# Softmax attention: maxima read from four banks, exponentials from two, rows normalised on GpSimd, one value product a step

## The edit

The maxima go over two banks at a time (two matmuls of 512 keys, one reduction of 1024), in two buffers of two banks: four banks. Reductions fall from 64 to 32 for each key head, and the step that joined the halves is gone. The scores go to two buffers of one bank, with one exponential of 512 columns for each head. The value product of the step before is made whole, 512 columns wide, between the second and the third score block. The normalisation goes from ScalarE (eight activations of 128 columns with scale and shift) to GpSimd (a multiplication over 1024 columns and two additions over 512), right behind its scales.

```diff
-MAX_PER_STEP = 2 * MAXES // MAX_HALF
+MAX_PER_STEP = MAXES // MAX_HALF
-        ps_s = ps("b_ps_s", [P, 2, 2 * HALF])
-        ps_m = ps("b_ps_m", [P, 2, HALF])
+        ps_s = ps("b_ps_s", [P, 2, HALF])
+        ps_m = ps("b_ps_m", [P, 2, PX])
...
+            def normalise(m, k):      # on GpSimd; gone from ScalarE
...
+                rows = xn[k][:].rearrange("p (t c) -> p t c", c=P)
+                pool.wait_ge(rstd_done[k], 4 * m + 4)
+                nc.gpsimd.tensor_tensor(rows, T[:, ds(m * PX, PX)].rearrange("p (t c) -> p t c", c=P),
+                                        by_tile(rstd[k][:]), ALU.mult).then_inc(scaled[k], 1)
+                pool.wait_ge(scaled[k], m + 1)
+                for half in range(2):
+                    tiles = slice(half * TILES // 2, (half + 1) * TILES // 2)
+                    nc.gpsimd.tensor_tensor(rows[:, tiles], rows[:, tiles], by_tile(shift[k][:, tiles]), ALU.add
+                                            ).then_inc(xn_done[k], 1)
...
             def reduce_unit(m, kv, u):
-                nc.vector.tensor_reduce(half_max[:, kv, u // 2, u % 2:u % 2 + 1], ps_m[:, u % 2, :], AX.X,
-                                        ALU.max).then_inc(m_free, 1)
+                nc.vector.tensor_reduce(maxes[:, kv, u:u + 1], ps_m[:, u % 2], AX.X, ALU.max).then_inc(m_free, 1)
...
-                        for pair in range(2):
+                        for j in range(GROUP):
+                            act.wait_ge(s_ready, GROUP * (STEPS * n + s) + j + 1)
                             positive(act, pv_done, STEPS * n + s - 1)
+                            nc.scalar.activation(probs[:, s % 2, j * HALF:(j + 1) * HALF], ps_s[:, j % 2], ACT.Exp
+                                                 ).then_inc(exp_done, 1)
...
-                    for pair in range(2 if steps and s < STEPS else 0):
-                        for unit in between[:1]:
-                            max_unit(*unit)
-                        del between[:1]
-                        scores(n, s, parity, pair)
-                    for part in range(2 if steps and s else 0):
-                        for unit in between[:1]:
-                            max_unit(*unit)
-                        del between[:1]
-                        products(n, s - 1, parity, part)
+                    for j in range(GROUP):
+                        if steps and s < STEPS:
+                            scores(n, s, parity, j)     # waits for exponential j - 2
+                        if j % 2 == 0:
+                            for unit in between[:1]:
+                                max_unit(*unit)         # two matmuls
+                            del between[:1]
+                        if j == 1 and steps and s:
+                            products(n, s - 1, parity)  # four matmuls of 512 columns
```

More of the change, by code:

```diff
@@ L542 @@
 MAX_HALF = 16
-MAX_PER_STEP = 2 * MAXES // MAX_HALF
-STATS_AT, NORM_AT = 26, 29
-STATS2_AT, NORM2_AT = 10, 13
+MAX_PER_STEP = MAXES // MAX_HALF
+STATS_AT = 26
+STATS2_AT = 10
 GATE_AT = 20
@@ L583, in attention_stage @@
         vs = sb("b_vs", [P, 2, TILES, KV, 2 * DK])
-        half_max = sb("b_halfmax", [P, KV, MAXES, 2])
-        maxes = sb("b_maxes", [P, MAXES])
+        maxes = sb("b_maxes", [P, KV, MAXES])
         m_parts = sb("b_mparts", [MAXES, 3, P], BF16)
@@ L628, in attention_stage @@
         rstd_done = [sem(f"b_rstd_done{k}") for k in range(2)]
+        scaled = [sem(f"b_scaled{k}") for k in range(2)]
         xn_done = [sem(f"b_xn_done{k}") for k in range(2)]
@@ L642, in attention_stage @@
         m_free = sem("b_m_free")
-        maxes_done = sem("b_maxes_done")
         mp_step = sem("b_mp_step")
@@ L727, in max_units @@
                 image, first, last = n, STEPS + s - MAX_FROM, STEPS + s - MAX_FROM
-            return [(image, i // (2 * MAXES), i % (2 * MAXES))
+            return [(image, i // MAXES, i % MAXES)
                     for i in range(first * MAX_PER_STEP, (last + 1) * MAX_PER_STEP)]
@@ L812, in scales @@
                 wait_apart(pool, mv_done[k], m + 1, passed)
-                positive(pool, xn_done[k], TILES * m)
+                positive(pool, xn_done[k], 2 * m)
                 nc.gpsimd.tensor_tensor(rstd[k][:], mv[k][:, :, 1], eps[:], ALU.add).then_inc(rstd_done[k], 1)
@@ L820, in scales, with by_tile @@
                 nc.gpsimd.tensor_tensor(shift[k][:], zero[:], shift[k][:], ALU.subtract).then_inc(rstd_done[k], 1)
+            def normalise(m, k):
+                positive(pool, xn_used[k], m)
+                if k:
+                    positive(pool, scattered, 2 * TILES * 16 * m)
+                def by_tile(x):
+                    return x.rearrange("p (t a) -> p t a", a=1).broadcast_to([P, x.shape[1], P])
+                rows = xn[k][:].rearrange("p (t c) -> p t c", c=P)
[7 more added lines that the diff above has]
+                                            ).then_inc(xn_done[k], 1)
             def part_three(dst, rows, m, k, half):
@@ L858, in scatter @@
                 pool.wait_ge(slot_done, m + 1)
-                wait_apart(pool, xn_done[1], TILES * (m + 1), passed)
+                wait_apart(pool, xn_done[1], 2 * (m + 1), passed)
                 for k in range(2):
@@ L870, in body @@
                     scales(0, 0)
+                    normalise(0, 0)
                 if prepare:
@@ L876, in body @@
                     scales(n - 1, 1)
+                    normalise(n - 1, 1)
                     count_earlier(n - 1)
@@ L880, in body @@
                     scales(n + 2, 0)
+                    normalise(n + 2, 0)
                 if finish:
@@ L896, in statistics @@
                 last.then_inc(stats_done[k], 1)
-                positive(dve, xn_done[k], TILES * m)
+                positive(dve, xn_done[k], 2 * m)
                 wait_apart(dve, stats_done[k], m + 1, passed)
@@ L917, in reduce_unit @@
             def reduce_unit(m, kv, u):
-                wait_at = m * (4 * MAXES) + kv * 2 * MAXES + u
-                dve.wait_ge(m_ready, wait_at + 1)
-                nc.vector.tensor_reduce(half_max[:, kv, u // 2, u % 2:u % 2 + 1], ps_m[:, u % 2, :], AX.X,
-                                        ALU.max).then_inc(m_free, 1)
+                dve.wait_ge(m_ready, (2 * m + kv) * MAXES + u + 1)
+                nc.vector.tensor_reduce(maxes[:, kv, u:u + 1], ps_m[:, u % 2], AX.X, ALU.max).then_inc(m_free, 1)
             def out_of(n, g):
@@ L1020, in minus_maxima @@
                 nc.vector.tensor_copy(m_parts[:, 2, :], m_rest2[:]).then_inc(mp_step, 1)
[L1022 to L1026, removed]
             def read_out(n, name):
@@ L1050, in body @@
                     units = max_units(n, s)
-                    for unit in units[:2]:
+                    for unit in units[:1]:
                         reduce_unit(*unit)
@@ L1054, in body @@
                         read_out(n, name)
-                    for unit in units[2:]:
+                    for unit in units[1:]:
                         reduce_unit(*unit)
@@ L1064, in body @@
                         slots_of(n - 1)
[L1065 to L1068, removed]
                     if steps and s and s % TILES == 0:
@@ L1085, in evacuate @@
                 nc.scalar.activation(dst, ps_x[:], ACT.Copy).then_inc(x_free, 1)
[L1087 to L1097, removed]
             def part_one(dst, rows, m, k, half, n, name, scale):
@@ L1135, in body @@
                 m = n + 1
-                if isinstance(n, int) and n < 0:
-                    normalise(0, 0, 0)
-                    normalise(0, 0, 1)
                 for s in range(STEPS):
@@ L1141, in body @@
                         read_out(n, name, 1 - parity)
-                    for at, there, image, k in ((NORM_AT, norm_ahead(n), n + 2, 0), (NORM2_AT, finish, n - 1, 1)):
-                        if there and s in (at, at + 1):
-                            normalise(image, k, s - at)
                     if s == FINISH_FILLS["logits"] + 2 and finish:
@@ L1148, in body @@
                     if steps:
-                        for pair in range(2):
-                            v = 2 * s + pair
-                            act.wait_ge(s_ready, 2 * STEPS * n + v + 1)
+                        for j in range(GROUP):
+                            act.wait_ge(s_ready, GROUP * (STEPS * n + s) + j + 1)
                             positive(act, pv_done, STEPS * n + s - 1)
-                            nc.scalar.activation(
-                                probs[:, s % 2, pair * 2 * HALF:(pair + 1) * 2 * HALF], ps_s[:, pair, :],
-                                ACT.Exp).then_inc(exp_done, 1)
+                            nc.scalar.activation(probs[:, s % 2, j * HALF:(j + 1) * HALF], ps_s[:, j % 2], ACT.Exp
+                                                 ).then_inc(exp_done, 1)
             act.wait_ge(const, 11)
@@ L1166, in transposes @@
             def transposes(n, m, k, name, half):
-                pe.wait_ge(xn_done[k], TILES * m + 4 * (half + 1))
```

(35 more changed lines are left out.)

## What the kernel has to compute

```python
def _L2_attn_ref(x, Wq, Wk, Wv, Wo):          # x: layer-normalised tokens
    q = (x @ Wq).reshape(b, s, N_HEADS, D_K)   # 8 heads of 16
    kk = (x @ Wk).reshape(b, s, N_KV, D_K)     # 2 key heads
    v = (x @ Wv).reshape(b, s, N_KV, D_K)
    q = q.reshape(b, s, N_KV, N_GROUPS, D_K)
    scores = jnp.einsum('bqkgd,btkd->bkgqt', q, kk) * inv_sqrt_dk
    attn = jax.nn.softmax(scores, axis=-1)
    out = jnp.einsum('bkgqt,btkd->bqkgd', attn, v).reshape(b, s, D_MODEL)
    return out @ Wo
t = t + _L2_attn_ref(_ln_t(t), ...)
t = t + _L2_ffn_ref(_ln_t(t), ...)             # normalised a second time
```

## Baseline

| what | value |
|---|---|
| median of 3 runs | 4922.97 us (4919.22 to 4936.47) |
| the profiled execution's own time | 4930.85 us |
| its span in the trace | 4929.1 us |
| mean granted TensorE clock | 0.931 |
| PE / DVE / ACT / POOL busy | 4184.6 / 3393.4 / 2106.6 / 2027.9 us |
| from 1000 to 2200 us, PE / DVE / ACT / POOL busy | 1106.5 / 1003.8 / 690.9 / 262.8 us |
| exponentials in those 1200 us (64 an image) | 602, mean 1019 ns |
| half products: matmul instructions, mean | 8192, 401 ns |
| GpSimd tensor by tensor, 128x512 f32 (another stage) | 1352 ns |

### Its profile

One profiled execution on the slowest core, in us unless ns is written; L12 is line 12 of the kernel. 1 busy time (PEld: TensorE's weight loads), 2 busy tenths in 40 slices (PEclk: granted clock), 3 DMA queues, 4 the chain that ended last, 5 costly groups with the idle time before them and its releaser, 6 DMA issues. The chain is left out here.

```text
span 4929.1 us, 79718 instructions
## 1 busy us (share of the span) xinstructions
PE 4184.6 (85%) x24362; PEld 2101.7 (43%) x24362; DVE 3393.4 (69%) x7602; ACT 2106.6 (43%) x3100; POOL 2027.9 (41%) x2141
## 2 busy tenths in 40 slices
PE   1538999999999999999669936888888879999999
PEld 0112333333333333333258823444544445666665
DVE  6838888888888888888356655565556546666665
ACT  1023555555555555555557721222222223333333
POOL 0310022222222222221245536777777745666665
PEclk9967999999999999999889967999999988999999
DMA  1971111111111111111033310000000000000000
GB/s 71 383 239 25 26 34 34 35 35 35 34 32 29 31 31 35 28 34 34 14 115 104 103 41 18 24 25 23 26 18 26 26 19 25 22 17 21 21 21 17
DMA packets 132999, 237.93 MB, mean 48 GB/s; under 512 B 27632, under 2 KB 32952, under 8 KB 132600
## 3 DMA queue, kind: packets, MB, share of 16 engines
q1 hardware_dynamic: 115736, 200.51, 15.2%
q0 software_dynamic: 16384, 33.59, 2.3%
q10 hardware_dynamic: 576, 0.02, 0.0%
HBM read 89.74 MB, written 144.31 MB: 47 GB/s over the span
## 5 line engine op out<-in xcount | busy, mean ns | idle before, releaser
L920 DVE TENSOR_REDUCE b_halfmax<-b_ps_m 128x1 f32<-128x512 f32 x2048 | 1341.5, 685 | 299.3 <-PE b_ps_m L1185 292.8
L1153 ACT ACTIVATE b_probs<-b_ps_s 128x1024 f32<-128x1024 f32 x1024 | 993.5, 1019 | 622.3 <-PE b_ps_s L1197 616.4
L1185 PE MATMUL b_ps_m<-b_ks,b_qs 96*128 96x512 bf16 x2048 | 827.1, 405 | 175.4 <-DVE b_halfmax L920 132.1
L1895 POOL TENSOR_TENSOR e_act_lo<-e_act,e_act_hi 128x512 fp32r<-128x512 f32 x384 | 519.0, 1352 | 360.3 <-DVE e_act_hi L1824 360.3
L1212 PE MATMUL b_ps_o<-b_probs,b_vs 128*32 128x256 f32 x8192 | 664.2, 401 | 0.6 <-ACT b_probs L1153 0.6
L1197 PE MATMUL b_ps_s<-b_qs,b_ks 99*128 99x512 bf16 x2048 | 633.5, 392 | 3.6 <-ACT b_probs L1153 3.2
L1185 PEld LDWEIGHTS b_ps_m<-b_ks,b_qs 96*128 96x128 bf16 x2048 | 203.1, 99 | 798.8 <-DVE b_halfmax L920 600.1
L2089 ACT ACTIVATE e_act<-e_ps_h,e_bias 128x512 f32<-128x512 f32 x384 | 263.8, 687 | 530.5 <-PE e_ps_h L2143 527.6
L1992 DVE TENSOR_TENSOR e_act<-e_act,e_ps_g 128x512 f32<-128x512 f32 x384 | 262.8, 684 | 303.7 <-ACT e_act L2089 284.8
L2517 POOL TENSOR_TENSOR d_q_wide<-d_raw,d_tab_q 128x512 f32<-128x512 f32 x256 | 319.4, 1268 | 50.6 <-ACT d_raw L2840 50.6
L2678 DVE TENSOR_TENSOR d_inner<-d_ps_s,d_decay 128x512 f32<-128x512 f32 x256 | 175.2, 684 | 237.5 <-PE d_ps_s L2947 237.3
(11 more groups left out here) (431 smaller groups left out, 7377.6 us busy)
## 6 DMA issues: line engine op xcount, KB each, us to landing
slots_out<-nothing SPq DMA_DIRECT2D x17, 4096.0 KB, 29.9
b_qs<-b_q_parts SPq DMA_DIRECT2D x96, 256.0 KB, 9.4
c_xin<-slots_in SPq DMA_DIRECT2D x71, 256.0 KB, 2.6
slots_out<-c_y_out SPq DMA_DIRECT2D x71, 256.0 KB, 2.0
b_q_parts<-b_qparts SPq DMA_DIRECT2D x16, 768.0 KB, 3.6
a_x<-in_x_dram SPq DMA_DIRECT2D x8, 1024.0 KB, 10.2
normalised_t<-d_xT SPq DMA_DIRECT2D x16, 512.0 KB, 2.6
e_xb<-normalised_t SPq DMA_DIRECT2D x32, 256.0 KB, 2.9
```

The lines of the kernel that those rows point to most:

```text
L920: nc.vector.tensor_reduce(half_max[:, kv, u // 2, u % 2:u % 2 + 1], ps_m[:, u % 2, :], AX.X, ALU.max).then_inc(m_free, 1)
L1153: nc.scalar.activation(probs[:, s % 2, pair * 2 * HALF:(pair + 1) * 2 * HALF], ps_s[:, pair, :], ACT.Exp).then_inc(exp_done, 1)
L1185: nc.tensor.matmul(ps_m[:, u % 2, :], qs[0:STACK, buffer, h * PX + qt * P:h * PX + qt * P + P], ks[0:STACK, buffer, kv * PX + half * HALF: ...
L1895: nc.gpsimd.tensor_tensor(act_lo[:, u % ring_a], act_buf[:, u % RING], act_hi[:, u % ring_a], ALU.subtract).then_inc(lo_done, 1)
```

## On the chip

New time over old: 0.9825, so faster.

The changed kernel took 4838.62 us (median of 8 runs, 4834.37 to 4845.11), the kernel before 4924.33 us (8 runs). The ratio is 0.9825, with a 95% interval of 0.9813 to 0.9837: 86 us less. The profiled execution has a span of 4838.3 us.

The account below looks back on a forecast made before the run. TensorE's own order was taken to set the pace where the change acts. Savings of 3 us (steps) and 4 us (VectorE waits) an image, times 16, gave 112 us; 95 were taken off 4923: 4828 us, range 4735 to 4935.

Parts of the forecast that it names:

- The sum: Attention stage: 3 us an image from TensorE's steps plus 4 from VectorE waits, 7 us, times 16 is 112 us.
- one term: TensorE's waiting for VectorE in the attention stage: half of 8 us an image expected to go, 4 us.
- the first: TensorE's steps of an image: from 98.6 to about 96 us, 3 us less, with TensorE's own order setting the pace.
- a whole product costs 1.1 us and two halves 1.34: Value product on TensorE: each half costs 0.67 us, one whole about 1.1, so a step's matmuls take 0.24 us less.
- the exponential loop of single banks: First score matmul of a step waits for the previous step's third exponential: 1.2 us against 0.87 of other matmuls, 0.33 lost.
- the 3.17 that the forecast comes to: Plain step after the change: 2.84 us of TensorE matmuls and about 0.33 us lost waiting for the exponential.
- The way to slower that was named: Exponential loop: hand-overs of 0.3 us and more, also binding in a step's second half, give 3.3 us steps, kernel 5000 us.
- TensorE's own order set the pace before: Attention steps of the kernel before: a plain step takes TensorE 3.08 us with no gap.
- half of TensorE's 8 us an image of waiting for VectorE would go: Attention stage: wider reductions, 2.45 us a step in place of 2.74, expected to save 4 us of idle time an image.
- an idle GpSimd: Row normalisation moves to GpSimd, taken as idle, and is done within the three steps until its use.
- a reduction of 1024 takes 1.22 us: VectorE's maxima: from 685 ns at 512 elements and 279 ns at 128, about 1.22 us at 1024, 2.45 a step.
- GpSimd needs 5.4 us for a normalisation: Row normalisation on GpSimd: at 1352 ns per 512 elements, some 5.4 us a call.

## Looking back

### Why the prediction was right, and where a step of it was off

The main cause: the value product made whole, in a kernel that has the rest of the change. With the product put back into halves in the changed kernel, the time rose by 60 of the 86 us (ratio to the kernel before 0.9947 in place of 0.9825). The whole product alone, in the kernel before, made it 41 us slower (1.0083), and the split of the banks alone (maxima in four banks, scores and exponentials one bank at a time) 7 us slower (1.0015). Neither pays by itself. From the kernel with the split alone the parts add up: 60 us for the whole product, 23 us for one reduction of 1024 in place of two of 512, 13 us for the normalisation on GpSimd, 96 in all, less 7 for the split, 89; 86 were measured.

A part of these microseconds went through TensorE's clock, of which the forecast had nothing. In the attention stage TensorE was at 1.2 GHz for 145 us before and 88 us after, and for 152 us with the product in halves. By estimate from these stretches the clock carried 25 to 28 of the 86 us, and 27 to 32 of the 60. Why the clock fell less often with the whole product is not shown.

Point by point:

- The forecast was 4828 us with a range of 4735 to 4935; 4838.6 us were measured. The range also held the kernel before with no change at all, so it said little by itself. The sum was 7 us an image and 112 in all, cut to 95 without a reason given. 5.0 us an image came between the first and the last exponential, 79 in all, and 6.6 us before the first image, of which the forecast had nothing. That the total came so near is in part luck: one term was too large, two that helped were not in it, and the first stood on a wrong reason.
- That a whole product costs 1.1 us and two halves 1.34: right. From TensorE's timelines they are 1.09 and 1.32 us.
- That the exponential loop of single banks costs a plain step (one without filler work) 0.33 us: right in kind, and too much. The wait is 0.20 us, and the plain step 3.05 us in place of the 3.17 that the forecast comes to. With exponentials over half the columns an unhindered step took 2.84 us and the kernel 28 us less. The way to slower that was named, hand-overs of 0.3 us, did not come about.
- The step that failed is that TensorE's own order set the pace before, "3.08 us with no gap". It was read from one step that happened to be unhindered; 32 such steps are 98.6 us, where an image took 127.6. Between 1000 and 1600 us the median of the plain steps was 3.85 us, and 3.62 at full clock; only three in ten took 3.08 to 3.11. VectorE, with four reductions of 685 ns a step and 215 us of other work in 1200, held many of them back (one such wait lasted 1.52 us), and the clock some more. So the forecast had plain steps become 0.09 us longer and only those with a filler shorter. At full clock the plain ones became 0.57 us shorter (3.62 to 3.05), those with a filler 0.24 (4.03 to 3.79). And TensorE's order by itself could be shortened without gain: the run with the whole product alone lost 41 us.
- What the product needs beside it is argued, not shown. Two banks hold 1.37 us of reducing and four hold 2.43, against the product's 1.0 us in which TensorE makes no maxima. In the run with two banks VectorE ran dry (0.63 us at one place) and TensorE then waited for it (0.73 us).
- That half of TensorE's 8 us an image of waiting for VectorE would go: a quarter went, from 8.0 to 6.0 us. With the normalisation left on ScalarE it fell to 2.5 us an image (24.3 us in 9.73 images). One cause is that "an idle GpSimd" was taken to be free. While it normalised, three small VectorE instructions took 0.8, 0.9 and 1.1 us in place of 0.2 to 0.3. The other, argued and not shown, is that on ScalarE the normalisation holds TensorE up, which gives VectorE time: there TensorE waited 45.7 us in 1200 for the score banks, on GpSimd 6.9. ScalarE's four bursts of 1.93 us an image then stand in the exponential loop, and all in all the move gained 13 us.
- That a reduction of 1024 takes 1.22 us: right, 1.21. The estimate drew its line through a row of another operation (279 ns at 128 elements), so it is a good guess and no more.
- That GpSimd needs 5.4 us for a normalisation: it took 4.0 (1.90 and two of 1.06). The 1352 ns it went by are of an instruction with another output type (fp32r).

Settled by the runs: what each part is worth in the changed kernel, and that neither the whole product, in the place where it was tried, nor the split of the banks pays alone. Not tried: the whole product with the split of the banks but without the wide reductions and without the move to GpSimd, so how the 60 us would divide there is by addition alone; and the whole product in the kernel before at another place of the step.

### What to carry to other kernels

Before a saving on an engine is counted, look at the spread of its steps over many, not at one clean step: the clean one tells what the engine could do, and the median what holds it. A long instruction in an engine's order can starve the engine that it feeds where the buffers between them hold little more work than the long instruction lasts (1.37 against 1.0 us here); these runs suggest, and do not prove, that the buffer be made deeper before instructions are merged. Look at the granted clock of both kernels before microseconds are put down to waits and instruction lengths. And an idle engine may not be free: ask what it shares with the one that is short.

### What the runs showed of the hardware

GpSimd blocks some VectorE instructions and not others. While GpSimd worked on fp32 rows in SBUF, VectorE's fp32 subtraction of two SBUF tiles of 32x128 took 1106 ns in place of 280, and its casts of the same size from SBUF 815 and 909 ns in place of 215; in the timeline each ended within about 0.1 us of the end of a GpSimd instruction. With the normalisation on ScalarE the subtraction took 280 ns again. Reductions from PSUM were not touched: the 21 that ran beside GpSimd's normalisation took 1214 ns, the others 1213. The Trainium skill, page "SBUF — State Buffer", section "Who interferes with whom", says that VectorE and GpSimd share a pair of SBUF ports under an exclusive lock. By the same section a VectorE instruction with two SBUF inputs contends with a GpSimd instruction that reads SBUF, casts can enter a mode that takes the shared pair, and tensor_reduce never contends on this chip. It also says that whichever engine issues first has the pair for its whole instruction and the other is fully blocked. The trace agrees: the cast at 1004.68 lasted 0.87 us, to 1005.55, where GpSimd's instruction, begun at 1003.58, ended at 1005.47.

GpSimd's fp32 tensor by tensor instruction took 1895 ns over 1024 columns (a multiplication) and 1061 over 512 (an addition); with fp32r as its output it took 1352 ns over 512 in another stage.

TensorE's product of eight instructions lasted 1.94 us with the granted clock at 1.2 GHz and 1.06 at 2.4. Kernels that differ only in parts of the attention stage spent from 88 to 198 us of it at the lower level.
